# An expert layer whose token list is served by 63 tiles of 256 rows and 10 of 128 rows instead of 72 of 256

### Which function is being tuned?

```python
# T = 8192 tokens, E = 8 experts, TOP_K = 2, cap = int(1.25 * T * 2 / 8) = 2560
probs = softmax(x_flat @ Wr.T)
topk_scores, topk_experts = top_k(probs, 2)
topk_scores = topk_scores / topk_scores.sum(-1)
y_fb = ffn(x_flat, fw1, fb1, fw2, fb2)               # the fallback network
for e in range(8):
    elig = (topk_experts == e).any(-1) & ~fallback
    kept, overflow = elig & (pos < cap), elig & (pos >= cap)   # pos: cumulative count
    y_flat[idx] += ffn(x_flat[idx], W1[e], b1[e], W2[e], b2[e]) * w[:, None]
    y_flat = where(overflow, y_fb, y_flat); fallback |= overflow
out = layernorm(x + y_flat)
# ffn(x) = gelu(x @ w1 + b1) @ w2 + b2, 256 -> 1024 -> 256, all float32
```

### Which lines change?

HT_MAX is the number of 128-row units that nine regions can need, 136. They are given out as NFULL = 63 tiles of two units and NHALF = 10 tiles of one, 73 tiles and 136 units in all (before: 72 tiles, 144 units). The full tiles are filled first, network by network; whatever units they don't cover go to the tiles of 128 rows. In the order of execution a tile of 128 rows (a half tile from here on) follows every sixth full tile: it stands at places 6, 13, ... 69 of 0 to 72. In a half tile the transposes, the `up` products, the gelus and copies handle 128 rows, and `down`, bias, scaling and scatter happen for one block. Both weights are fetched as for a full tile.

```diff
-NTILE = (T * TOPK + NETS * (RT - 1)) // RT
+HT_MAX = (T * TOPK + NETS * (P - 1)) // P
+NFULL = (HT_MAX - NETS) // 2
+NHALF = max(HT_MAX - 2 * NFULL, NETS)
+NTILE = NFULL + NHALF
+EVERY = NFULL // NHALF
```

The table in `tile_list` is made in two parts, for the full tiles and for the half ones:

```diff
-                then(dve.tensor_tensor(more[:], capped[:]..., level[:]..., ALU.is_gt))
-                then(dve.tensor_reduce(tiles_of[:], more[:], AX.X, ALU.add))
-                then(dve.tensor_tensor_scan(upto[:], ones[:, 0:NETS], tiles_of[:], 0.0, ALU.mult, ALU.add))
...
+                dve.tensor_tensor(more[:, 0], over_levels(capped[:]), over_rows(level[:]), ALU.is_gt)
+                then(dve.tensor_tensor(more[:, 1], over_levels(capped[:]), over_rows(level2[:]), ALU.is_gt))
+                then(dve.tensor_reduce(tiles_of[:], more[:], AX.X, ALU.add))
+                dve.tensor_tensor_scan(upto[:], ones[:, 0:NETS], tiles_of[:, 1], 0.0, ALU.mult, ALU.add)
+                then(dve.tensor_tensor(halves[:], tiles_of[:, 0], tiles_of[:, 1], ALU.add))
+                dve.tensor_scalar(upto_a[:, 1:], upto[:], float(NFULL), None, ALU.min)
...
+                for lo, hi, ends, hop in ((0, NFULL, upto_a[:, 1:], jump), (NFULL, NTILE, upto_r[:], jump_r)):
+                    n = hi - lo
+                    then(dve.tensor_tensor(past[:, lo:hi], tile_n[:, lo:hi]..., over_nets(ends, n), ALU.is_ge))
+                    then(dve.tensor_tensor(moved[:, lo:hi], past[:, lo:hi], over_nets(hop[:], n), ALU.mult))
```

In `ffn`:

```diff
+    ORDER = []
+    for i in range(NFULL):
+        ORDER.append(i)
+        if i % EVERY == EVERY - 1 and i // EVERY < NHALF:
+            ORDER.append(NFULL + i // EVERY)
+    def blocks(t):
+        return KB if ORDER[t] < NFULL else 1
+    BEFORE = [sum(blocks(x) for x in range(t)) for t in range(NTILE + 1)]
...
-                sp.dma_start(xin[:, t % NX], xg_d[bass.ds(row, RT), :].rearrange("(p k) e -> p k e", k=KB)).then_inc(x_in[t % NX], 16)
+                sp.dma_start(xin[:, t % NX, 0:kb], xg_d[bass.ds(row, kb * P), :].rearrange("(p k) e -> p k e", k=kb)).then_inc(x_in[t % NX], 16)
...
-                    sp.wait_ge(y_out, (t - 1) * KB)
+                    sp.wait_ge(y_out, BEFORE[t - 1])
...
-                    for k in range(KB):
+                    for k in range(blocks(t)):
                         mm = pe.transpose(px[:, c, k * P:(k + 1) * P], xin[:, n, k, c * P:(c + 1) * P], ident[:])
...
+                w = blocks(t) * P
-                        mm = pe.matmul(ph[:, h % 4, 0:RT], w_up[:, n, ...], xt[:, n, c, :], ...
+                        mm = pe.matmul(ph[:, h % 4, 0:w], w_up[:, n, ...], xt[:, n, c, 0:w], ...
...
-                for k in range(KB):
-                    if t >= 1:
-                        pe.wait_ge(y_out, (t - 1) * KB + k + 1)
+                for k in range(blocks(t)):
+                    if tiles_with(k, t) >= 1:
+                        pe.wait_ge(y_out, BEFORE[max(x for x in range(t) if blocks(x) > k)] + k + 1)
...
-                    act.activation(hid[:, t % 2, h, :], ph[:, h % 4, 0:RT], ACT.Gelu,
+                    act.activation(hid[:, t % 2, h, 0:w], ph[:, h % 4, 0:w], ACT.Gelu,
```

More of the change, by code:

```diff
@@ L908, in merge @@
         region = sb("region", [P, NETS])
-        more = sb("more", [P, NETS, T // RT])
-        tiles_of = sb("tiles_of", [P, NETS])
+        more = sb("more", [P, 2, NETS, T // RT])
+        level2 = sb("level2", [P, T // RT])
+        tiles_of = sb("tiles_of", [P, 2, NETS])
+        halves = sb("halves", [P, NETS])
         upto = sb("upto", [P, NETS])
+        upto_a = sb("upto_a", [P, NETS + 1])
+        upto_c = sb("upto_c", [P, NETS])
+        upto_r = sb("upto_r", [P, NETS])
+        whole = sb("whole", [P, NETS + 1])
+        single = sb("single", [P, NETS])
+        shift = sb("shift", [P, NETS])
         jump = sb("jump", [P, NETS])
+        jump_r = sb("jump_r", [P, NETS])
         past = sb("past", [P, NTILE, NETS])
@@ new lines, in tile_list @@
+                then(dve.tensor_scalar(level2[:], level[:], float(P), None, ALU.add))
+                dve.memset(upto_a[:, 0:1], 0.0)
+                dve.memset(whole[:, NETS:NETS + 1], 0.0)
+                dve.tensor_tensor(more[:, 0], over_levels(capped[:]), over_rows(level[:]), ALU.is_gt)
+                then(dve.tensor_tensor(more[:, 1], over_levels(capped[:]), over_rows(level2[:]), ALU.is_gt))
+                then(dve.tensor_reduce(tiles_of[:], more[:], AX.X, ALU.add))
+                dve.tensor_tensor_scan(upto[:], ones[:, 0:NETS], tiles_of[:, 1], 0.0, ALU.mult, ALU.add)
@@ new lines, in tile_list @@
+                then(dve.tensor_tensor(halves[:], tiles_of[:, 0], tiles_of[:, 1], ALU.add))
+                dve.tensor_scalar(upto_a[:, 1:], upto[:], float(NFULL), None, ALU.min)
+                then(dve.tensor_tensor_scan(upto_c[:], ones[:, 0:NETS], halves[:], 0.0, ALU.mult, ALU.add))
+                dve.tensor_tensor(whole[:, 0:NETS], upto_a[:, 1:], upto_a[:, 0:NETS], ALU.subtract)
+                then(dve.scalar_tensor_tensor(out=upto_r[:], in0=upto_a[:, 1:], scalar=-2.0, in1=upto_c[:], op0=ALU.mult, op1=ALU.add))
@@ new lines, in tile_list @@
+                dve.scalar_tensor_tensor(out=single[:], in0=whole[:, 0:NETS], scalar=-2.0, in1=halves[:], op0=ALU.mult, op1=ALU.add)
+                dve.tensor_tensor(shift[:], whole[:, 1:], whole[:, 0:NETS], ALU.subtract)
+                then(dve.scalar_tensor_tensor(out=jump[:], in0=whole[:, 0:NETS], scalar=-float(RT), in1=region[:], op0=ALU.mult, op1=ALU.add))
+                then(dve.scalar_tensor_tensor(out=jump_r[:], in0=single[:], scalar=-float(P), in1=region[:], op0=ALU.mult, op1=ALU.add))
@@ L1170, in tile_list @@
+                then(dve.scalar_tensor_tensor(out=row_f[:, NFULL:], in0=tile_n[:, NFULL:], scalar=float(P), in1=row_f[:, NFULL:], op0=ALU.mult, op1=ALU.add))
+                then(dve.scalar_tensor_tensor(out=row_f[:, NFULL:], in0=whole[:, 0:1].to_broadcast([P, NHALF]), scalar=float(RT), in1=row_f[:, NFULL:], op0=ALU.mult, op1=ALU.add))
                 then(dve.tensor_scalar(row_f[:], row_f[:], float(SPARE), None, ALU.min))
@@ L1215, in ffn, with tiles_with @@
     KB = RT // P
+    ORDER = []
[3 more added lines that the diff above has]
+            ORDER.append(NFULL + i // EVERY)
+    assert sorted(ORDER) == list(range(NTILE))
+    def blocks(t):
+        return KB if ORDER[t] < NFULL else 1
+    BEFORE = [sum(blocks(x) for x in range(t)) for t in range(NTILE + 1)]
+    def tiles_with(k, t):
+        return sum(blocks(x) > k for x in range(t))
     with ExitStack() as es:
@@ L1248, in load_rows @@
             def load_rows(t):
-                row = sp.value_load(row_i[0:1, t:t + 1], min_val=0, max_val=SPARE)
+                q, kb = ORDER[t], blocks(t)
+                row = sp.value_load(row_i[0:1, q:q + 1], min_val=0, max_val=SPARE)
                 if t >= NX:
@@ L1386, in _ @@
                     for k in range(KB):
-                        pool.wait_ge(added[k], t * 16)
-                for k in range(KB):
-                    pool.wait_ge(y_out, t * KB + k + 1)
+                        pool.wait_ge(added[k], tiles_with(k, t) * 16)
+                for k in range(blocks(t)):
+                    pool.wait_ge(y_out, BEFORE[t] + k + 1)
                     pool.tensor_scalar(yo[:, k], ysum[:, t % 2, k], wgt[:, n, k:k + 1], 1.0, ALU.mult, ALU.mult).then_inc(scaled, 1)
-                for k in range(KB):
-                    pool.wait_ge(scaled, t * KB + k + 1)
+                for k in range(blocks(t)):
+                    pool.wait_ge(scaled, BEFORE[t] + k + 1)
                     pool.indirect_dma_start(acc_d, bass.IndirectOffsetOnAxis(ids[:, n, k:k + 1], 0), yo[:, k], None,
@@ L1395, in _ @@
             for k in range(KB):
[L1396 removed]
+                pool.wait_ge(added[k], 16 * tiles_with(k, NTILE))
 def combine(nc, a, acc_d, out):
```

51 lines of the change are left out of this document (28 added, 23 removed).

### What does the profiler show before the change?

The page is one execution under the profiler, slowest core; times in us unless marked ns, Lnnn a source line. Parts: engine busy times, 40 slices in busy tenths (PEclk is TensorE's granted clock), DMA queues, the critical chain, the costliest instruction groups (busy, mean ns, idle before and its releaser), DMA issues. The chain is left out here.

```text
span 3639.7 us, 61970 instructions
## 1 busy us (share of the span) xinstructions
PE 3310.5 (91%) x20980; PEld 2150.7 (59%) x20980; DVE 2145.7 (59%) x5133; ACT 2132.4 (59%) x4135; POOL 1311.8 (36%) x1788
## 2 busy tenths in 40 slices
PE   7995999999999999999999995981999999999992
PEld 4553544445454454545445452871888888888882
DVE  5666888888888888888888882672111111111115
ACT  4554988889888888988888892120332232222321
POOL 3333444344444444434444440076232222322321
PEclk9997999999999999999999997985999999999996
DMA  6666223233232323323232323563566565665656
GB/s 200 210 220 180 54 68 88 62 99 81 68 80 69 91 74 82 80 76 90 70 80 70 83 62 99 179 220 133 178 197 199 184 203 191 192 203 183 200 190 206
DMA packets 301101, 481.73 MB, mean 132 GB/s; under 512 B 63746, under 2 KB 200580, under 8 KB 282370
## 3 DMA queue, kind: packets, MB, share of 16 engines
q1 hardware_dynamic: 263170, 425.29, 38.9%
q0 software_dynamic: 26880, 35.87, 4.7%
q10 hardware_dynamic: 10752, 16.78, 1.2%
HBM read 323.47 MB, written 153.89 MB: 131 GB/s over the span
## 5 line engine op out<-in xcount | busy, mean ns | idle before, releaser
L770 DVE CUSTOM_DVE_ANT_0 tot<-sc,gbias 128x1024 f32<-128x1024 f32 x1024 | 1239.6, 1211 | 18.9 <-PE sc L670 12.6
L635 POOL TENSOR_SCALAR gbias<-slab_a,gs 128x484 f32<-128x484 f32 x1024 | 684.7, 670 | 982.3 <-DVE negm L770 952.7
L822 ACT ACTIVATE probs<-tot,negm 128x640 f32<-128x640 f32 (+2 forms) x1024 | 766.0, 748 | 94.0 <-DVE negm L770 92.0
L670 PE MATMUL sc<-ks,qs 120*128 120x512 bf16 x2048 | 619.7, 384 | 84.0 <-DVE negm L770 45.0
L1330 ACT ACTIVATE f_hid<-f_ph,f_w_up 128x256 f32<-128x256 f32 x576 | 273.4, 475 | 721.5 <-PE f_ph L1291 721.5
L831 ACT ACTIVATE far_t<-fb 128x512 f32<-128x512 f32 (+1 forms) x1024 | 580.8, 567 | 107.6 <-PE fb L707 98.0
L782 DVE COPY near_t<-pb 128x256 f32<-128x256 f32 (+1 forms) x1024 | 398.2, 389 | 216.6 <-PE pb L691 209.7
L1291 PE MATMUL f_ph<-f_xt,f_w_up 128*128 128x256 f32 x2304 | 511.5, 380 | 5.8 <-DMA f_w_up<-in_w_up 5.1
L1303 PE MATMUL f_py<-f_w_down,f_hid 128*128 128x256 f32 x2304 | 509.0, 379 | 0.0
L841 ACT ACTIVATE near_t<-pa 128x256 f32<-128x256 f32 (+1 forms) x1024 | 448.7, 438 | 69.7 <-PE pa L682 55.2
L1291 PEld LDWEIGHTS f_ph<-f_xt,f_w_up 128*128 128x128 f32 x2304 | 439.3, 191 | 66.5 <-DMA f_w_up<-in_w_up 5.5
(11 more groups left out here) (164 smaller groups left out, 2968.5 us busy)
## 6 DMA issues: line engine op xcount, KB each, us to landing
f_w_down<-in_w_down SPq DMA_DIRECT2D x72, 1152.0 KB, 5.3
f_w_up<-in_w_up SPq DMA_DIRECT2D x72, 1028.0 KB, 7.9
xg_d<-fill SPq DMA_DIRECT2D x113, 260.0 KB, 2.8
ks<-k_d SPq DMA_DIRECT2D x192, 128.0 KB, 4.3
qs<-q_d SPq DMA_DIRECT2D x384, 64.0 KB
f_xin<-xg_d SPq DMA_DIRECT2D x72, 260.0 KB, 5.4
v_d<-vt SPq DMA_DIRECT2D x16, 1024.0 KB, 6.1
vs<-v_d SPq DMA_DIRECT2D x32, 512.0 KB, 5.2
```

Source lines behind the costliest of these rows:

```text
L635: pool.tensor_scalar(gbias[x % NG][:, SIDE:SIDE + BAND], slab[:, hh, :], gs[u % 2][:, i, hh:hh + 1], 1.0, ALU.mult, ALU.mult).then_inc(gbi ...
L670: mm = pe.matmul(sc[:, x % 2, c * 512:(c + 1) * 512], qs[u % 2][0:120, hh, i * P:(i + 1) * P], ks[u % 2][0:120, hh, c * 512:(c + 1) * 512] ...
L770: dve.tensor_tensor_reduce(tot[x % 2][:], sc[:, x % 2, :], gbias[x % NG][:, w:w + N], -1.0, 3.0e38, ALU.add, ALU.min, negm[h % 2][:, c:c + ...
L822: act.activation(probs[x % 2][:, 0:hi - lo], tot[x % 2][:, lo:hi], ACT.Exp, bias=negm[h % 2][:, c:c + 1], scale=-1.0).then_inc(near_done, 1)
```

### How long did it take before?

| | us |
|---|---|
| median of 3 runs | 3640.37 |
| lowest, highest | 3640.27, 3645.22 |
| the profiled execution's own time | 3641.7 |
| its span | 3639.7 |
| TensorE busy in the span | 3310.5 (91%) |

### What was predicted before the run?

TensorE's streaming of moving columns was taken as the bound: 56.3 us less work, plus 5 us of waits for `w_up`, other engines at nothing, gives -51.3 and a forecast of 3589 us, range 3582 to 3604.

### What happened to the run time?

| | before | changed |
|---|---|---|
| median, us | 3642.8 (4 runs) | 3592.4 (4 runs) |
| lowest to highest | 3640.27 to 3646.16 | 3588.02 to 3598.81 |
| the profiled execution's own time | 3641.7 | 3588.0 |
| its span | 3639.7 | 3586.1 |

A forecast was written before the change was run, and what follows sets the result against it.

The forecast's parts named there:

- What bounds: Stage ffn: the moving columns TensorE must stream set the time, 14.26 us a tile with no gap.
- h+1: The place right after half tile h; its `w_up` loses 3.39 us of time because `up` of h is shorter.
- The half tile, 7.20 us: TensorE: transposes 0.22, `down` 3.46, `up` 3.52 us at 0.110 a record; ten take 72.0, replacing nine full tiles' 128.3.
- The waits, 5 us: TensorE waits for `w_up` of the two places after each half tile: 0.5 us per half tile, 5 in all.
- margin of 3.44: Time in us between `w_up` landing, at the median, and TensorE wanting it, in the kernel before.
- 0.1 of restart: Part of the 0.5 us of waiting taken for each half tile: about 0.1 us for TensorE's restart.
- The sign by which I meant to see it: Profile after: TensorE idle on the DMA of `w_up` about 5 us beyond the first tile's 5.1.
- ScalarE, GpSimd, merge at nothing: Shorter gelus fit, GpSimd's delay costs at most a few tenths, and the scatters hide merge's longer tile list: cost nothing.
- Sum: Whole kernel: -56.3 of TensorE work plus 5 of waiting, -51.3 us; profiled execution 3641.7 to 3590.4.
- The weight load as pace: Rival, `up` of half tiles: 190 ns loads set the step, `up` takes 6.08 us; 3613 us; chance 0.12.
- The late queue: Rival, SyncE: every `w_up` behind a half tile lands after 9.3 us, 17 us in all; 3601; chance 0.12.
- Slower than before: Rival: late `w_up` stops TensorE 5.14 us and lowers its clock, 7.7 per half tile; 3661; chance 0.03.

The follow-up runs named there:

- full_up: The changed kernel with `up` of half tiles streaming 256 columns as before; 3618.8 us, ratio 0.9948 to before, stage ffn 1026.4 us.
- order_up: The changed kernel with SyncE issuing `w_up` of the next tile ahead of `w_down` of this one; 3584.5 us, ratio 0.9851, stage ffn 989.0 us.
- up64: The changed kernel with `up` of half tiles streaming only 64 columns, output not the reference's; 3588.6 us, ratio 0.9871, stage ffn 994.7 us.
- tail_order: The changed kernel with its ten half tiles last and `w_up` issued ahead of `w_down`; 3591.0 us, ratio 0.9866, stage ffn 998.9 us.
- tail: The changed kernel with all ten half tiles one behind the other at the list's end; 3598.6 us, ratio 0.9895, stage ffn 1003.5 us.
- tail_light: The changed kernel with half tiles last and only half of `w_down`'s columns fetched for them; 3601.5 us, ratio 0.9892, stage ffn 1007.2 us.

### Why was the prediction right, step by step?

- *What bounds.* TensorE's stream of columns: right, shown by `full_up` (+30.6: 33.4 more of stream, less the waits at h+1, which go) and `order_up` (-56.2).
- *The half tile, 7.20 us.* By `order_up`: 3 x 14.25 less the stretch from up(5) to up(8), 2644.24 - 2608.49 = 35.75, leaves 7.0 us saved, 7.25 for the half tile. The one piece that no row could show, a step of 0.110 at 128 columns, measured 0.112. So the streams save 9 x 14.25 - 10 x 7.24 = 55.8 us, not 56.3. The steps of `up64`, the changed kernel and `full_up`, 0.110, 0.112 and 0.216 us for 64, 128 and 256 columns, are the longer of load and stream, not their sum. The page "TensorE: Matmul & The Clock Gate" of the Trainium skill (Part 3, The mechanism) says that a load overlaps running matmuls only when it targets another row group, which would make it the sum; these steps differ from that sentence, and the same section also lets a load into the background weight buffer go ahead.
- *The waits, 5 us.* Right in place, h+1 and h+2, and in cause, and somewhat small: 6.4 us from start to start, 3.4 at h+1 and 3.0 at h+2, and 6.8 in the whole stage against `order_up`. The term was sized from the median landing of all loads, 7.8; the twenty loads behind half tiles land after 8.2, which takes 0.4 from the margin of 3.44 and makes each of the two some 0.35 late. The first step after a wait is 0.10 us longer, as the 0.1 of restart had it. The sign by which I meant to see it, 5 us of idle time in TensorE's rows, was the weaker measure: the PE rows have 2.7 and the PEld rows 8.9, and only the starts tell what was lost.
- *ScalarE, GpSimd, merge at nothing.* Right for the kernel as it is. GpSimd was closer than I made it: in `tail_order` its chain of additions becomes the bound. With six full tiles between half ones TensorE's rows have no wait on it.
- *Sum.* -56.3 + 5 = -51.3 forecast for the profiled execution; its stage shows -49.5, its whole span -53.6, the medians -50.4. The two small errors, 0.5 too much for the streams and 1.4 too little for the waits, point the same way. That the profiled time came 2.4 below the forecast in spite of them is the luck of the 4.5 us ahead of the stage.
- *Rivals.* The weight load as pace: fell with the step of 0.112. The late queue (1.7 us for each half tile): it is late each time, as that rival had it, but by 0.64 us, close to the 0.5 of the forecast. Slower than before: the longest wait put down to `w_up` in the stretch is 1.2 us, and the clock didn't fall. In `tail`, after a wait of 3.06, the clock did fall, so the mechanism exists, but it was met only in the kernels with a run of half tiles without full ones between.

### What carries over to other kernels?

In these float32 kernels a product costs the longer of its stream and a floor that comes with its weight load, so narrow the moving side until the two meet (128 columns here) and no further. When a step is shortened, look for the transfer that had its time by that step; if its margin is smaller than what you save, first look at its place in the issuing queue, then at buffers and bandwidth. Spread the short steps among long ones: here both chains behind them, of loads (8.9 us a place in `tail`) and of scatters (up to 11.0 in `tail_order`), take longer than a short step of 7.24.

### What did the hardware show beyond that?

- A float32 load of 128 x 128 weights with its product repeats every 0.110 us at 64 moving columns, though each load is reported as 190 ns.
- The same 1028 KB land after 4.8 us when the 1152 KB of `w_down` have landed before their issue (`order_up`) and after 8.0 when they are issued 2.2 us behind them (the changed kernel).
- The DMA engines moved 322 GB/s at a share of 0.95 with TensorE at work, and 195 at 0.61: 339 and 320 for a whole share. Share times period serves as the time that the data need only for places that move the same bytes.
- The clock fell to 1.2 GHz after a wait of 3.06 us in `tail` and stayed up after one of 2.62 in the same profile; in `tail_light` it fell after one of 2.21 too. So the length of the last wait alone does not tell.
- The indirect addition of 128 rows of 1 KB lands 6.1 us after issue in the median when `w_up` is spread out (`order_up`), 7.9 in the changed kernel and 7.7 before.
